# Attention 2 loop: at a switch of head groups, the value products of the new group's first unit stand behind the scores of the unit that follows

## The diff under test

TensorE's loop runs over n and issues the values of unit n - 7. At the three values of n where that unit opens a new group (units 32, 64 and 96), its value products are left out; they are issued in the next round, behind that round's scores and ahead of the value products of the next unit. What every engine waits for, and all other orders, stay as they are.

```diff
@@ -1237,7 +1237,11 @@
                     scores(n)
                 if TURN_LAG2 <= n < U + TURN_LAG2 and turned_by_tensor(n - TURN_LAG2):
                     turn(n - TURN_LAG2)
-                if n >= LAG2:
+                opens_group = n - LAG2 > 0 and (n - LAG2) % (GH2 * NT) == 0
+                follows_opening = n - LAG2 > 1 and (n - LAG2) % (GH2 * NT) == 1
+                if follows_opening:
+                    values(n - LAG2 - 1)
+                if n >= LAG2 and not opens_group:
                     values(n - LAG2)
```

## The computation

```
q = _fq_sym(q, axis=-1)          # 16 heads x 1024 queries x 16
k = _fq_sym(k, axis=-1)
v = _fq_sym(v, axis=2)
attn = einsum('bhqd,bhkd->bhqk', q, k)
attn = softmax(attn, axis=-1)
attn = _fq_unsigned(attn, axis=-1)
out = einsum('bhqk,bhkd->bhqd', attn, v)
return out @ Wp + bp
```

## Where the time went without the edit

| | before |
|---|---|
| median of 3 runs | 944.0 us (943.21 to 946.29) |
| span of the profiled execution | 941.6 us |
| TensorE busy | 735.4 us (78%) |
| VectorE busy | 551.5 us (59%) |
| ScalarE busy | 372.5 us (40%) |
| GpSimd busy | 343.9 us (37%) |
| loop of 128 units, first to last VectorE product | 270.2 to 453.8 us |
| VectorE busy in the stretch 336 to 366 us | 28.23 us |
| ScalarE busy in the same stretch | 29.42 us |
| the same stretch, share of the DMA engines | 1.07 |
| granted TensorE clock, 336 to 366 us | 0.96 |
| granted TensorE clock, 322 to 326, 326 to 330, 330 to 334 us | 0.55, 0.50, 0.67 |

### One profiled run, no edit

The page is one execution under the profiler, slowest core; times in us unless marked ns, Lnnn a source line. Parts: engine busy times, 40 slices in busy tenths (PEclk is TensorE's granted clock), DMA queues, the critical chain, the costliest instruction groups (busy, mean ns, idle before and its releaser), DMA issues.

```text
span 941.6 us, 14328 instructions
## 1 busy us (share of the span) xinstructions
PE 735.4 (78%) x5159; PEld 509.5 (54%) x5204; DVE 551.5 (59%) x1280; ACT 372.5 (40%) x673; POOL 343.9 (37%) x364
## 2 busy tenths in 40 slices
PE   5987899992567777777797992693876489999998
PEld 3444554561535555555665881362444457777776
DVE  2897847329779999989368453928676520000004
ACT  4002033222389898989520333241663122111220
POOL 2931310654137776767303715500230170000124
PEclk9997899996779898988699996696988579999999
DMA  6311217895029999999811668100013144333413
GB/s 223 127 56 46 49 42 226 195 125 48 1 44 181 170 179 163 179 164 179 174 45 45 152 122 279 42 2 0 1 42 139 46 118 142 104 103 104 149 45 117
DMA packets 139218, 102.78 MB, mean 109 GB/s; under 512 B 109714, under 2 KB 124300, under 8 KB 137102
## 3 DMA queue, kind: packets, MB, share of 16 engines
q1 hardware_dynamic: 130472, 79.10, 34.8%
q0 software_dynamic: 7760, 22.16, 11.7%
q10 hardware_dynamic: 918, 0.62, 0.2%
HBM read 65.34 MB, written 11.33 MB: 81 GB/s over the span
## 4 chain that ended last, share of the span: by engine, by line
PE 33%; issue 13%; DVE 11%; ACT 4%; DMA 3%; POOL 3%; POOLq 0%; DVEq 0%; ACTq 0%
PE psum L2291 8%; PE psum L2273 7%; PE psum L1608 3%; DVE xnT L1399 2%; PE psum L214 2%; PE psum L1885 2%; ACT both L1292 2%; DMA both<-grouped_y_dram,idx 1%; POOL both L561 1%; PE psum L1623 1%; PE psum L1208 1%; PE psum L1468 1%; DMA both<-both 1%; PE psum L614 1%; PE psum L628 1%
## 5 line engine op out<-in xcount | busy, mean ns | idle before, releaser
L1399 DVE TENSOR_SCALAR_CACHE_REDUCE xnT<-psum,both 128x1024 bf16<-128x1024 f32 x128 | 157.7, 1280 | 16.4 <-PE psum L1208 16.2
L1119 POOL TENSOR_SCALAR both<-both 128x1024 f16<-128x1024 f32 x128 | 133.7, 1045 | 83.7 <-ACT both L1292 76.8
L1292 ACT ACTIVATE both<-psum,both 128x1024 f32<-128x1024 f32 x128 | 153.7, 1208 | 14.8 <-DVE xnT L1399 14.4
L1208 PE MATMUL psum<-both 128*128 128x512 bf16 x215 | 77.5, 432 | 40.2 <-ACT both L1292 32.9
L2358 DVE COPY both<-psum 128x256 f32<-128x256 f32 (+1 forms) x21 | 8.9, 422 | 141.5 <-PE psum L2291 141.5
L2291 PE MATMUL psum<-both 128*128 128x256 f32 (+1 forms) x384 | 85.5, 380 | 0.6 <-issue 0.6
L1229 PEld LDWEIGHTS psum<-both 128*128 128x128 f16 x1024 | 64.1, 99 | 26.5 <-issue 12.7
L2273 PE MATMUL psum<-both 128*128 128x320 f32 x256 | 74.4, 445 | 3.8 <-ACT both L549 3.8
L2291 PEld LDWEIGHTS psum<-both 128*128 128x128 f32 (+1 forms) x384 | 65.4, 172 | 19.8 <-issue 3.7
L2327 ACT ACTIVATE both<-psum 128x320 f32<-128x320 f32 x64 | 28.0, 437 | 121.3 <-PE psum L2273 121.3
L1229 PE MATMUL psum<-both 128*128 128x16 f16 x1024 | 68.4, 172 | 9.2 <-DVE xn L1408 6.9
(11 more groups left out here) (373 smaller groups left out, 1525.2 us busy)
## 6 DMA issues: line engine op xcount, KB each, us to landing
both<-in_l_experts SPq DMA_DIRECT2D x50, 384.0 KB, 4.0
both<-in_l_experts SPq DMA_DIRECT2D x16, 1024.0 KB, 5.7
grouped_y_dram<-both SPq DMA_DIRECT2D x31, 128.0 KB
ctok<-in_ctx SPq DMA_DIRECT2D x2, 1024.0 KB, 8.1
both<-kpad_dram SPq DMA_DIRECT2D x1, 2048.0 KB, 8.0
moe_xn_dram<-xn POOLq DMA_DIRECT2D x4, 512.0 KB, 3.9
moe_y_dram<-both POOLq DMA_DIRECT2D x7, 256.0 KB, 4.9
both<-both SPq DMA_TRANSPOSE x96, 3.5
```

The costliest lines, as they stand in the source:

```text
L1119: nc.gpsimd.tensor_scalar(r2[n % RSLOTS2], e2[:, n % ESLOTS2, :], 255.0, HALF_BASE, ALU.mult, ALU.add).then_inc(sem("r2_ready"), 1)
L1208: last = nc.tensor.matmul(bank[2 * (n % SRING2) + half], qz2[:, h % 2, h // 2, t * P:(t + 1) * P], kT2[:, h // 2, half * 512:(half + 1) * ...
L1292: nc.scalar.activation(e2[:, n % ESLOTS2, :], scores_at(n), ACT.Exp, bias=bias2[:, n:n + 1], scale=s2[:, t * H2 + h:t * H2 + h + 1], accum ...
L1399: nc.vector.tensor_scalar(scaled2[n % 2], scores_at(n), ns2[:, t * H2 + h:t * H2 + h + 1], None, ALU.mult, ALU.min, accum_out=bias2[:, n:n ...
```

## A guess before measuring

The prediction took VectorE to set the pace in the attention 2 loop. Three switches at 0.81 us each gave 2.4 us off 944.0, so 941.5 us (rounded), with 939.2 to 944.0 as the range.

## Timing with the edit

About level: a run takes 0.35% less time than it did.

| | before | after |
|---|---|---|
| median | 943.93 us (22 runs) | 941.40 us (22 runs) |
| ratio after / before | | 0.9965, 95% interval 0.9952 to 0.9978 |
| span of the profiled execution | 941.6 us | 939.7 us |
| loop: start of the first to start of the last VectorE product | 182.38 us | 177.91 us |
| VectorE's waits for scores (whole kernel) | 16.2 us | 12.1 us |

The ratio means 3.3 us less (2.1 to 4.5), the medians differ by 2.5 us. The profiled executions differ by 1.9 us only, although the loop is 4.5 us shorter in the second; its first product starts 1.1 us later, and the rest was lost behind the loop. So the loop is compared inside the loop.

A forecast was written before the change was run, and what follows sets the result against it.

The forecast's parts named there:

- VectorE sets the pace there: Attention 2 loop: VectorE's products run mostly back to back; it idles 1.62, 1.18 and 1.63 us at the three head-group switches.
- The first product goes at once, and the second waits: After each scale-out: VectorE starts its first product at once; two units' value products then stand ahead of the next scores.
- What stays gained at a switch is one unit's scores: At each of three switches: TensorE's queue is shorter by one unit's scores, about 0.81 us, 2.4 us in all.
- If TensorE idles less and keeps a better clock: At the three switches: a better TensorE clock could bring up to the whole 4.43 us of VectorE's idle time.
- ScalarE and the DMA may take a little back: Attention 2 loop: ScalarE and DMA transposes are nearly as full as VectorE; their waits may lose a little gain again.
- Later release of the turned buffers makes it slower: At switches: opening unit's value products free their turned buffer later, the full transposing DMA queue never catches up, about 945 us.

## Review

### Why the prediction was right, and where its sum was off

The main cause of the measured gain, 3.3 us (2.1 to 4.5): at a switch of head groups VectorE no longer waits for scores that stood, in TensorE's order, behind value products which themselves waited for VectorE's scale-out. VectorE's waits at the three switches fell from 4.43 to 1.14 us. With seven switches in place of three the same exchange took 6.8 us off (ratio 0.9928; 941.3 against 946.9 us by the medians). With TensorE given the same scores to compute in its idle time, but unannounced, so that VectorE got them as late as before, the kernel with seven switches had the same better clock and gained nothing (947.1 us). Made at twelve places where nothing waits for a scale-out, the exchange gave nothing that could be measured (ratio 0.9998, 0.9973 to 1.0024). At three switches the times alone don't separate the order from the clock: with the scores only computed twice the ratio was 0.9975 (0.9952 to 0.9998), with the change 0.9965. The kernels with seven do.

Point by point:

- VectorE sets the pace there, and its 1.62, 1.18 and 1.63 us behind the scale-outs come from the order: right. Taking a further step, with two units' scores ahead of the waiting value products, removed the last 0.38 us at each switch too, and the loop fell from 177.91 to 176.84 us, by three times that.
- The first product goes at once, and the second waits, since two units' value products then stand ahead of its scores: right, a wait of 0.38 us in place of the first product's 1.18 to 1.63. That TensorE keeps its program order is what makes the wait. The Trainium skill, page "PSUM — Partial Sum Buffer", section "Engine vs sequencer instructions", says that matmuls start and complete in program order. The trace agrees: in the kernel before, TensorE stood idle 1.83 us at the first switch, with the next scores ready to be computed behind the value products.
- What stays gained at a switch is one unit's scores, 0.81 us, the same at all three, 2.4 us in all: this is the term that was mis-sized. The second product started 2.90, 2.45 and 2.91 us after the scale-out before and 1.58 us after it at all three now: 1.32, 0.87 and 1.33, in all 3.5 us. Two things were wrong in it. First, the gain of the order isn't the length of the scores. Where the clock was at 2.4 GHz the scores take 0.43 us, but the second product came 0.81 us earlier: 2.39 us behind the scale-out in the old order with seven switches, 1.58 us in the new. In the old order the first product waited 1.18 us and VectorE's own product, 1.21 us from start to start, set when the second could begin; in the new the second waits for one more unit's value products, 0.40 us, and for nothing else that is new. So what comes back is one product less one unit's value products, 1.21 - 0.40 = 0.81 us. At 1.2 GHz it is 0.88 to 0.90 us (2.90 us in the old order, 2.02 and 2.00 us at the two slow switches of the kernel with seven). That the prediction's 0.81, the length of the scores at 1.2 GHz, is the same number was luck. Second, the prediction took the three gaps as alike, while two of them were at 1.2 GHz all through and the other in part; after, none of the second products waited at that level. With the order alone worth 3 x 0.81 = 2.4 us, the other 1.1 us at the switches goes with the clock.
- If TensorE idles less and keeps a better clock, up to the whole 4.43 us comes: the clock did rise, but the size was wrong. The granted clock was 0.886 in the mean of 22 executions with the change and 0.879 in 31 without it; with seven switches it was 0.877 in the old order, 0.884 in the new, and 0.886 with the scores only computed twice; with the exchange at the twelve other places it stayed at 0.880. So it rose in each kernel whose TensorE got scores to compute in that idle time. Even with the first scores at 2.4 GHz at all three switches 1.14 of the 4.43 us stayed. What the clock is worth in time stays open: with seven switches it brought nothing that the runs show (ratios 1.0042 and 1.0041), with three it went with 0.2 to 4.5 us less.
- ScalarE and the DMA may take a little back: not seen. VectorE's waits for scores away from the switches were 11.8 us before and 11.0 after, and 8.2 and 8.3 us with seven switches in the old and the new order.
- Later release of the turned buffers makes it slower: it didn't happen. Even the further step, which releases two of them later, took 937.5 us by the median, 7.2 us less than before by the ratio.

Two things stay open. One is how the measured 3.3 us divide. The loop became 4.5 us shorter in the one pair of traces. A kernel with the order at the switches left as it was and a granted clock of 0.91 in the loop had 180.1 us there, and the change, at 0.90, 177.9 us; at the same clock the order took 5.4 us off the loop with seven switches. By both the order is worth 2.2 to 2.3 us at three switches, an estimate from single traces, and the rest goes with the clock or with chance. The other is how much of the further step's 7.2 us (4.1 to 10.3) is its own: its loop shows 1.07 us beyond the change's, its granted clock was the highest of all, 0.890 in the mean, and behind the loop its profiled execution was 1.9 us quicker at a better clock.

### What to carry to other kernels

Where an engine waits, in its program order, for a consumer to clear a buffer, look at what stands behind that wait and whether the same consumer needs it next; if so, put it ahead. The price of the old order is read off the consumer's idle time, but what comes back is the distance to its second piece of work, old against new (2.39 less 1.58 us here), and not the length of the piece that was moved (0.43 us). More such places, seven in place of three here, show an effect of a few tenths of a per cent that one pair of traces can't. And where work moves into TensorE's idle time, compare the granted clock of all executions, and build a kernel that has the better clock without the new order; here that is what told the two apart.

### What the runs showed that was not expected

- Four more hold-ups of VectorE cost less than their sum: with seven switches in the old order VectorE's waits at switches grew by 5.2 us and its waits elsewhere fell by 3.6.
- TensorE's granted clock differs from switch to switch and from one execution to the next within the same code: 0.50 and 1.00 behind neighbouring switches, which moves a wait from 1.18 to 1.62 us, and 0.55 or 0.74 behind the loop, which moves 7.77 us of transposes and projection to 9.69.
- Scores that are computed twice, to no use, in TensorE's idle time raised the granted clock of the whole execution from 0.877 to 0.886 with seven switches, and the time stayed the same (947.1 and 946.9 us).
